# 32 experts: the results of the last two quarters of tokens are added by accumulating transfers

**Profile.** The page is one execution under the profiler, slowest core; times in us unless marked ns, Lnnn a source line. Parts: engine busy times, 40 slices in busy tenths (PEclk is TensorE's granted clock), DMA queues, the critical chain, the costliest instruction groups (busy, mean ns, idle before and its releaser), DMA issues.

```text
span 1531.8 us, 27209 instructions
## 1 busy us (share of the span) xinstructions
PE 1215.2 (79%) x10040; PEld 866.1 (57%) x10040; DVE 1013.6 (66%) x1928; ACT 788.8 (51%) x1629; POOL 700.9 (46%) x689
## 2 busy tenths in 40 slices
PE   6698988324971778778789489988998999986996
PEld 2387876213650334444358234456776777876996
DVE  6888988841224988888473554468976785654774
ACT  4798786102640357777822335546665655331442
POOL 1399986674773700000044300036861881044553
PEclk9799999556995879999989789998999999987998
DMA  6498791113324322211011332120000004001113
GB/s 229 174 306 273 231 357 65 46 49 87 95 75 160 123 67 63 63 52 33 8 31 32 111 112 67 52 77 1 1 1 1 1 1 165 1 31 47 49 46 101
DMA packets 75508, 133.48 MB, mean 87 GB/s; under 512 B 12771, under 2 KB 39846, under 8 KB 74736
## 3 DMA queue, kind: packets, MB, share of 16 engines
q1 hardware_dynamic: 66448, 115.45, 23.1%
q0 software_dynamic: 8064, 13.87, 2.8%
q10 hardware_dynamic: 864, 2.43, 0.5%
HBM read 95.69 MB, written 38.38 MB: 88 GB/s over the span
## 4 chain that ended last, share of the span: by engine, by line
PE 53%; DVE 13%; issue 9%; POOL 8%; ACT 8%; DMA 5%; SPq 2%; POOLq 0%; DVEq 0%; ACTq 0%
PE ps L1924 6%; POOL xe L1177 3%; PE ps L4180 3%; DVE sb_arena L1990 3%; PE ps L2291 3%; ACT sb_arena L2238 2%; POOL sb_arena L1076 2%; PE ps L707 2%; PE ps L2274 2%; PE ps L2541 2%; PE ps L3261 2%; PE ps L1280 1%; PE ps L4147 1%; PE ps L4148 1%; PE ps L4149 1%
## 5 line engine op out<-in xcount | busy, mean ns | idle before, releaser
L1990 DVE TENSOR_REDUCE sb_arena<-ps 128x2 f32<-128x1024 f32 (+2 forms) x192 | 211.2, 1131 | 58.0 <-PE ps L2527 33.9
L2238 ACT ACTIVATE sb_arena<-ps 128x512 f32<-128x512 f32 (+1 forms) x320 | 160.4, 554 | 54.4 <-PE ps L2291 50.6
L894 DVE TENSOR_TENSOR_SCAN sb_arena<-ps,sb_arena 128x1024 f32<-128x1024 f32 x64 | 144.1, 2278 | 16.8 <-ACT ps L978 14.8
L2022 POOL CAST sb_arena<-sb_arena 128x8 bf16<-128x8 f32 (+2 forms) x32 | 6.6, 205 | 288.0 <-DVE sb_arena L1990 149.4
L1924 PE MATMUL ps<-sb_arena 128*32 128x256 f32 (+3 forms) x1856 | 113.9, 352 | 0.4 <-ACT sb_arena L2480 0.2
L1177 POOL DMA_INDIRECT xe<-sb_arena x80 | 79.9, 998 | 39.6 <-issue 27.6
L1076 POOL TENSOR_TENSOR sb_arena<-sb_Wreg,sb_arena 128x1024 f32<-128x1024 f32 x32 | 75.2, 2384 | 46.4 <-DMA sb_arena<-bcrows 41.6
L1650 POOL DMA_INDIRECT y<-sb_arena x80 | 77.8, 972 | 37.8 <-ACT sb_arena L1597 21.3
L707 PE MATMUL ps<-sb_const,sb_arena 128*128 128x128 f32 x768 | 93.4, 278 | 0.0
L707 PEld LDWEIGHTS ps<-sb_const,sb_arena 128*128 128x128 f32 x768 | 90.5, 195 | 0.5 <-issue 0.5
L2291 PE MATMUL ps<-sb_arena 51*128 51x256 bf16 (+2 forms) x768 | 60.2, 248 | 28.6 <-ACT sb_arena L2238 28.2
(11 more groups left out here) (520 smaller groups left out, 3404.6 us busy)
## 6 DMA issues: line engine op xcount, KB each, us to landing
sb_arena<-bcrows SPq DMA_DIRECT2D x80, 512.0 KB, 5.5
xe<-sb_one SPq DMA_DIRECT2D x31, 260.0 KB, 6.6
sb_Wreg<-e0w SPq DMA_DIRECT2D x24, 256.0 KB, 7.4
sb_arena<-xe SPq DMA_DIRECT2D x16, 325.0 KB, 3.3
y<-sb_zero SPq DMA_DIRECT2D x20, 256.0 KB, 6.5
sb_Wreg<-e1w SPq DMA_DIRECT2D x16, 256.0 KB, 2.8
sb_Wreg<-e3gu SPq DMA_DIRECT2D x1, 4096.0 KB, 12.5
sb_arena<-y SPq DMA_DIRECT2D x6, 512.0 KB, 4.8
```

Of the source, the lines that this page charges most:

```text
L894: e.tensor_tensor_scan(self.hh[i % 3], k.pair(2 * (i % 2)).rearrange("p c t -> p (c t)"), self.dB[i % 3], 0.0, MUL, ADD).then_inc(S.scan.s ...
L1990: e.tensor_reduce(dst, src, AX.X, MAX).then_inc(S.mxr.sem, 1)
L2238: e.activation(self.PT[s % 4][:, 2 * h:2 * h + 2, 0:n], bank[:, :, 0:n], ACT.Exp, scale=self.scale).then_inc(S.ex.sem, 1)
```

**Old kernel.**

- time, median of 3 runs: 1535.01 us (1533.62 to 1537.81)
- profiled execution: 1533.58 us, span 1531.8 us
- PE / DVE / ACT / POOL busy: 1215.2 / 1013.6 / 788.8 / 700.9 us
- chain that ended last: PE 53%, DVE 13%, issue 9%, POOL 8%, ACT 8%, DMA 5%

**Task.**

```python
w, idx = _gate(xf, wg)                 # 4 of 32 experts for each token
...                                    # dest: a place of its expert, at most cap = 320
xe = xp[buf_tok].reshape(E, cap, DIM)
h = jax.nn.silu(jnp.einsum('ecd,edh->ech', xe, w1)) * jnp.einsum('ecd,edh->ech', xe, w3)
out = jnp.einsum('ech,ehd->ecd', h, w2) * buf_w.reshape(E, cap, 1)
y = jnp.zeros((N + 1, DIM), x.dtype).at[buf_tok].add(out.reshape(E * cap, DIM))[:N]
z = jax.nn.silu(xf @ sw1) * (xf @ sw3) @ sw2
return (y + z).reshape(shape)
```

**Modification.** The loads of tiles 8 to 15 into yg and VectorE's adds of them are dropped. In their place GpSimd, behind its last scatter, waits for the scatters to land and for the shared expert's adds, and issues eight transfers on its own queue. Each reads one result (q) of four tiles from y, 256 KB in pieces of 512 bytes, and adds it to k.X in SBUF. Two groups (tiles 8 to 11, tiles 12 to 15) alternate; a transfer waits until the one before of its group has landed. VectorE waits for all four of a group ahead of its statistics.

```diff
-            row0=240, row1=240, row2=240, row3=240, row4=160, row5=160, front=16, back0=16, back1=16, back2=16, back3=16)
+            row0=240, row1=240, row2=240, row3=240, row4=160, row5=160, front=16, back0=16, back1=16, row6=64, row7=64)
...
-        self.back = [S.back0, S.back1, S.back2, S.back3]
...
-        for sig, i, n in ((S.front, 0, 2), (S.back0, 2, 2), (S.back1, 4, 4), (S.back2, 8, 4), (S.back3, 12, 4)):
+        for sig, i, n in ((S.front, 0, 2), (S.back0, 2, 2), (S.back1, 4, 4)):
             e.dma_start(self.yg[:, i:i + n], self.y[512 * i:512 * (i + n), :].rearrange("(i p q) d -> p i q d", i=n, q=4)).then_inc(sig.sem, 16)
...
-        self.add_tiles_dve(e, w, S.back2, 8, 4)
+        w.wait_ge(S.row6, 64)
         tile_stats(k, e, w, range(8, 12), S.stats)
-        self.add_tiles_dve(e, w, S.back3, 12, 4)
+        w.wait_ge(S.row7, 64)
         tile_stats(k, e, w, range(12, 16), S.stats)
         self.after.ln.chunk_dve(e, w, 2)
...
+        for u in range(10, 16):
+            self.wait_put(w, u)
+        w.wait_ge(S.sx, 4)
+        for q in range(4):
+            for sig, i in ((S.row6, 8), (S.row7, 12)):
+                w.wait_ge(sig, 16 * q)
+                rows = self.y[512 * i:512 * (i + 4), :].rearrange("(i p q) d -> p i q d", i=4, q=4)
+                e.dma_start(k.X[:, i:i + 4, :], rows[:, :, q], accum_op=ADD).then_inc(sig.sem, 16)
```

**After the run.** The edit cost 0.83% of the run time.

The changed kernel took 1549.08 us (median of 10 runs, 1542.6 to 1555.16) against 1535.21 us for the kernel before (10 runs): ratio 1.0083, 95% interval 1.0059 to 1.0108, or some 14 us slower. The profiled execution's span is 1547.3 us, against 1531.8 us.

A forecast was written before the change was run, and what follows sets the result against it. A serial tail after GpSimd's last scatter bounds the core, TensorE waiting for GpSimd's norm tile. That tile 6 us late, less 2 us of VectorE's freed time, plus 1 us for accumulating: +5 us, 1540 us, range 1533 to 1551.

The forecast's parts named there:

- the main path: Next layer's start: GpSimd reaches its norm tile only after issuing the fourth round, about 6 us late, holding TensorE.
- the length of the first round: First accumulating transfers on GpSimd's queue, sharing busy engines with SyncE's remaining 2 MB and rope: estimated at 6 us.
- The allowance of 1 us for accumulating: GpSimd's transfers into k.X: about 1 us added in case accumulating rows move slower than plain ones.
- The fourth round's issue: End of GpSimd's chain: issued at about 495.6, after rounds of 6, 6 and 5 us and some 2 us for issue.
- What VectorE gave back: VectorE behind GpSimd's late norm tile: time freed by dropping eight adds takes back some 2 us of the delay.
- TensorE's first products: TensorE's first L2330 pair, done at about 499.6, before VectorE's L2398 at 501.83: caps the gain at about 2 us.

**Why the forecast of +5 us held in direction, and the loss was larger.**

The change replaced loads and vector adds of tiles 8 to 15 by eight accumulating transfers on GpSimd's queue, in four rounds that wait for one another. The forecast was 1540 us (1533 to 1551) against 1535.0 before; measured were 1549.1 us against 1535.2, inside the range but nearly three times the forecast loss. The forecast had the main path right (GpSimd reaches the next layer's norm tile late, and TensorE waits for it) and mis-sized its terms. All "us after the scatter" below are counted from the start of GpSimd's last scatter into y.

**The main cause: GpSimd stands in its queue through the rounds, and accumulating makes the rounds long.** GpSimd issues the last two transfers 26 and 28 us after the scatter, and only behind them comes the norm tile that TensorE waits for: TensorE's start went from 16.6 to 30.3 us after the scatter. With the kernel before left as it was, but GpSimd held in small transfers until 4.7 us later still, the rotation (VectorE's first work on the next layer's projections) came 17.1 us late and the time was 1556.9 us, though nothing was accumulated. So the held queue alone suffices for the whole loss.

**The late landing is a second hold, hidden beneath the first.** In all seven profiles the rotation starts either 2.0 us after the last statistics of tiles 8 to 15, or 9.6 to 10.5 us after TensorE's start, whichever is later. The second path runs over ScalarE, whose square root for chunk 2 (tiles 8 to 11) stands in its program behind the projections' copies: in the changed kernel the statistics ended at 509.7 us and the square root ran at 513.24. In the kernel before the two were nearly level: the statistics gave 25.4 + 2.0 = 27.4, and TensorE's start 16.6 + 10.5 = 27.1. In the changed kernel they are 33.9 + 2.0 = 35.9 and 30.3 + 9.6 = 39.9. Moving GpSimd's norm tiles ahead of the third round took away the first hold alone: TensorE started 10.6 us sooner, but the rotation met the second hold at 35.1, and the time was 1548.5 us (ratio to the kernel before 1.0073, interval 1.0040 to 1.0106, so not to be told from the changed kernel's 1549.1). With plain copies in place of the accumulating ones (the experts' results of tiles 8 to 15 are then left out), and the norm tiles moved too, the rotation came at 29.2 and the time was 1541.1 us.

**The step that failed: the length of the first round.** The forecast took 6, 6 and 5 us for three rounds, from plain loads of 512 KB and 1 MB. From its issue to the next round's it was 13.1 us for the first (478.59 to 491.65), and 5.4 and 5.0 us for the next two (to 497.01 and 501.97). The first was over twice its estimate. Rounds two and three came out near theirs, in part by luck: the estimate was for plain transfers, the second beside SyncE's loads, while from 491.65 to 501.97 us GpSimd's queue alone moved bytes, and the accumulating itself made the rounds long. That the engines are shared in the first round was right, how they are shared was not: while both queues had work, GpSimd's got 23 GB/s (0.14 MB in 6 us), and 125 GB/s when the same rows were plainly copied (0.50 MB in 4 us). With the first transfer held back until SyncE's third load of y had landed, it was issued 8.7 us later and landed 0.6 us later.

**The allowance of 1 us for accumulating was too small.** The same 2.10 MB took 2.75 times the DMA engines' time as with plain copies, 4224 packets for 640, and behind SyncE's loads a round took 4.4 to 4.7 us where plain copies took 3.1. By page "DMA: Bandwidth & Descriptors" of the Trainium skill, section "Anatomy of one DMA — SWDGE (gpsimd) path", a transfer takes 2.0 us plus its bytes at 436 GB/s; for the two transfers of a round, taken as one of 512 KB, that is an estimate of 3.2 us. The plain copies agree with that, the accumulating ones do not. The plain copies alone, with the queue's order kept, took 1545.4 us and brought the rotation from 39.9 to 33.0 us, 6.9 us sooner where the forecast had allowed 1 us.

**The fourth round's issue was given no time.** The forecast had some 2 us of issue from the scatter's landing up to the fourth round, and set the norm tile at the moment of that round's issue. Ahead of the first round 0.7 us passed (the scatter landed 2.1 us after its start, the first transfer was issued at 2.8), and the issue between rounds is part of the 13.1, 5.4 and 5.0 us above. An accumulating transfer occupied GpSimd for 1.27 us, a plain one for 0.75. The fourth round's first issue was at 501.97 and the norm tile at 504.63, another 2.7 us.

**What VectorE gave back was about 0.4 us, not 2.** TensorE's start slipped by 13.8 us and the rotation by 12.5, so 1.3 us came back between them. Most of that is TensorE's own:

```profile
496.54 1.97 PE L2319 MATMUL ps<-sb_Wreg 128*64 128x512 f32 x2 [0.68 <-ACT sb_Wreg L439]
...
499.02 0.30 ACT L376 ACTIVATE sb_rs<-sb_ln,sb_const 128x4 f32<-128x4 f32 x1
...
491.00:500.00 9.00, 7.53 (x14) 2.81 (x15) 8.62 (x29) 2.55 (x6) 0.68 (x2) 0.51 0.17 72
...
511.00:516.00 5.00, 4.35 (x10) 1.63 (x10) 2.34 (x9) 2.02 (x5) 1.73 (x2) 0.95 0.30 78
```

The first three lines are of the kernel before, the last of the changed kernel; the last two are windows (us, busy us of TensorE, its weight loads, VectorE, ScalarE and GpSimd, granted clock, DMA share, GB/s). The second pair of products ahead of ScalarE's copies took 1.97 us before and 1.07 in the changed kernel (at 511.65). TensorE's granted clock was 0.51 (its lower level, 1.2 GHz) through the first 9 us of its work before, and 0.95 from 4.9 us after its start in the changed kernel, nearly all of it at 2.4 GHz; it had idled 34.9 us before that work in the one and 48.6 in the other. So the square root ran 8.0 us after TensorE's start before, and 7.1 in the changed kernel (513.24 - 506.10). Only the rest, 0.4 us, is the statistics' hold on the rotation that fell away. These are single executions, and the moment at which the clock rises was not varied. The forecast had looked at TensorE's first products (done at 499.6 before) and not at ScalarE's square root, which stood on the path too. The 5.7 us of adds taken off VectorE turned into waiting: it stood 12.9 us for the landing of the transfers.

**What to carry to other kernels.**

An accumulating transfer is not a free add: count its rounds one behind the other, at their price on the busy DMA engines, and see what stands behind them in the issuing engine's program, because all of that waits too. Before sizing a delay, write down every path that meets at the next joint; here two holds, of 12.5 and 8.5 us, stood at the same rotation, so taking away the longer one brought TensorE forward by 10.6 us and the rotation by only 4.8. A queue of small packets got a small part of the bytes beside one of large packets here, so a chain of such transfers that started beside a bulk load gained little from its early start.

**What the runs showed that was not expected.**

- Accumulating 512-byte rows from DRAM into SBUF went packet by packet of about 500 bytes (2.10 MB in 4224), while plain copies of the same rows went in packets of some 3.3 KB (2.10 MB in 640).
- Transfers of only 64 KB on GpSimd's queue took 5.0 to 5.9 us while SyncE's loads ran, and about 2 us otherwise.
- The time shows more loss than the first scores of the next layer, which came 11.5 us late in the changed kernel (64.7 for 53.2 us after the last scatter): 2.4 us more there, and 1.1 to 4.2 us more in the five variants that were run. This sets medians of the time against single profiled executions, so a part may be chance. Another may be TensorE's clock: 120 to 140 us behind those scores the changed kernel's granted clock was 0.83 of 2.4 GHz for one stretch of 20 us, between stretches of 1.00, with the kernel before at 1.00 there. Windows of 660.4 to 680.4 and 680.4 to 700.4 us of the changed kernel (busy us of each engine, clock, DMA share, GB/s):

```profile
660.40:680.40 20.00, 16.78 (x203) 8.25 (x203) 14.49 (x18) 12.77 (x26) 1.57 (x8) 0.83 0.18 51
680.40:700.40 20.00, 15.49 (x243) 7.88 (x243) 17.30 (x28) 14.82 (x29) 1.61 (x8) 1.00 0.16 49
```

  TensorE did 203 products in the slower stretch and 243 in the next. The clock was 0.50 from about 662 to 668 us, though no wait of TensorE there was over 0.9 us; from 658 to 660 us it was busy for 0.89 us, and in the same place of the kernel before for 0.96 (646 to 648 us), where the clock stayed at 1.00. Three other kernels had such a stretch as well: the changed one with the norm tiles moved forward (0.83), the changed one with its first transfer held behind the loads (0.66), and the kernel before with GpSimd held (0.68). The two with plain copies had none, and the first of them shows the 4.2 us all the same, so the clock is not the whole of it. Nothing was run that sets the clock alone, and why the stretch came with the later starts stays open.
